# The decay operand of the scans read from PSUM instead of SBUF, in a four-layer residual stack

## The edit

The 16 decays of a partition are copied by ScalarE once a lane and block into 16 columns of the lane's PSUM bank, behind the 256 columns that the mixes write. The scans read their decay column from there. The mix of trace d waits for the scans of trace d-1 where it waited for their product, and the first mix waits for the copy.

```diff
-SIDE_ACT = (["x_hi", "ctx_hi", "h1", "soma", "mod", "gate"] + ...
+SIDE_ACT = (["x_hi", "ctx_hi", "h1", "soma", "mod", "gate", "alpha"] + ...
...
@@ tensor, side(b, s, j)
                     if d == 0:
-                        pe.wait_ge(l_act[s], act_at(b, "gate"))
+                        pe.wait_ge(l_act[s], act_at(b, "alpha"))
...
                     else:
-                        pe.wait_ge(l_dve[s], dve_at(b, f"mul{d - 1}"))
+                        pe.wait_ge(l_dve[s], dve_at(b, f"scan{d - 1}"))
...
                 elif j == 27:
-                    pe.wait_ge(l_dve[s], dve_at(b, f"mul{ND - 1}" if b == 0 else "t_lo"))
+                    pe.wait_ge(l_dve[s], dve_at(b, f"scan{ND - 1}" if b == 0 else "t_lo"))
@@ scalar, side(b, s, j), after the gate's tanh
+                    if b == 0:
+                        act.wait_ge(su_dve, su(SETUP_DVE, "alpha"))
+                    act.wait_ge(l_act[s], act_at(b, "gate"))
+                    activate(ps[:, S:S + ND], alpha[:, 0:ND], ACT.Copy).then_inc(l_act[s], 1)
@@ vector, side(b, s, j)
                     mine(f"mul{d}")
+                    if d == 0:
+                        dve.wait_ge(l_act[s], act_at(b, "alpha"))
                     for h in range(DH):
-                        last = V.tensor_tensor_scan(tr[:, h, :], alpha[:, d:d + 1].broadcast_to([P, S]),
+                        last = V.tensor_tensor_scan(tr[:, h, :], ps[:, S + d:S + d + 1].broadcast_to([P, S]),
                                                     tr[:, h, :], 0.0, ALU.mult, ALU.add)
```

More of the change, by code:

```diff
@@ L169 @@
            + ["tgate", "proj", "var", "attn", "score", "xT", "probT", "pooled"])
-SIDE_ACT = (["x_hi", "ctx_hi", "h1", "soma", "mod", "gate"] + [f"w{d}" for d in range(ND)]
+SIDE_ACT = (["x_hi", "ctx_hi", "h1", "soma", "mod", "gate", "alpha"] + [f"w{d}" for d in range(ND)]
             + ["t_hi", "tgate", "p_hi", "cen", "sq", "q_hi", "std", "attn", "exp", "xT", "probT"])
```

## The computation

```python
def causal_ema(b, tau_raw):                     # along the positions
    alpha = jnp.exp(-jax.nn.softplus(tau_raw))
    def step(h, bt):
        h = alpha * h + bt
        return (h, h)
    ...
ctx = causal_ema(x, tau_ctx)
wg = sigmoid(concat([x, ctx]) @ Wg.T + bg)
gated = x * wg
mod = 0.5 + sigmoid(gelu(x @ Wn1.T + bn1) @ Wn2.T + bn2)          # 16 values a position
traces = vmap(lambda tau, m: causal_ema(gated * m[..., None], tau))(tau_raws, mod)   # 16 traces
temporal = einsum('dbtc,dc->btc', traces, softmax(blend, 0))
out = (gelu(x @ Wsoma.T + bsoma) * sigmoid(temporal @ Wtemp.T + btemp)) @ Wout.T
x = x + layernorm(out)
x = x + pooled_attention(x)
x = x + (1 - sg) * experts(x) + sg * shared(x)
x = x + head(x)
```

## Where the time went without the edit

| | |
|---|---|
| median of 3 runs | 3145.71 us (3137.66 to 3146.37) |
| profiled execution: time, span | 3139.24 us, 3137.3 us |
| busy: PE, DVE, ACT, POOL | 2929.3, 1960.2, 1661.5, 1223.9 us |
| DVE busy from 0 to 80 us, from 80 to 150 us | 64.07, 59.06 us |
| scans L876 from 0 to 80 us, from 80 to 150 us | 36.56 us for 36, 33.77 us for 30 |
| PE busy from 0 to 80 us, from 80 to 150 us | 29.01, 22.10 us |
| PE busy, each 500 us from 500, 1000, 1500, 2000 us | 459.18, 483.23, 493.83, 495.30 us |
| granted TensorE clock, mean of the span | 0.972 |

### One profiled run, no edit

One profiled execution on the slowest core, in us unless ns is written; L12 is line 12 of the kernel. 1 busy time (PEld: TensorE's weight loads), 2 busy tenths in 40 slices (PEclk: granted clock), 3 DMA queues, 4 the chain that ended last, 5 costly groups with the idle time before them and its releaser, 6 DMA issues.

```text
span 3137.3 us, 36776 instructions
## 1 busy us (share of the span) xinstructions
PE 2929.3 (93%) x13102; PEld 2339.7 (75%) x13102; DVE 1960.2 (62%) x2695; ACT 1661.5 (53%) x2954; POOL 1223.9 (39%) x900
## 2 busy tenths in 40 slices
PE   3398998999898989999999999999999999999998
PEld 2276776778677768787877778787787888888887
DVE  7858869786966675747576475755667443333343
ACT  3355565666554665554564556554565445333454
POOL 2324434443544343524344254433444333333333
PEclk6699999999999999999999999999999999999999
DMA  1112222222211131111131112111121112111131
GB/s 56 59 54 71 74 79 66 75 86 80 74 46 44 41 106 36 46 49 41 43 89 44 41 45 77 41 46 41 41 87 52 51 43 80 54 58 51 44 118 41
DMA packets 75943, 185.96 MB, mean 59 GB/s; under 512 B 9320, under 2 KB 22000, under 8 KB 75760
## 3 DMA queue, kind: packets, MB, share of 16 engines
q1 hardware_dynamic: 74480, 179.41, 19.1%
q0 software_dynamic: 1280, 4.20, 0.4%
HBM read 179.38 MB, written 4.19 MB: 59 GB/s over the span
## 4 chain that ended last, share of the span: by engine, by line
PE 72%; DVE 16%; issue 6%; ACT 4%; POOL 0%; DMA 0%; DVEq 0%; ACTq 0%; SPq 0%; POOLq 0%
PE bank L412 16%; PE bank L413 15%; PE bank L414 15%; PE ps_out L412 8%; PE ps_out L414 7%; PE ps_out L413 7%; DVE trace L876 5%; DVE w_lo L948 3%; DVE trace L873 2%; DVE hid L972 1%; PE bank L470 1%; PE bank L405 1%; DVE acc L986 1%; ACT w_hi L695 1%; ACT L726 1%
## 5 line engine op out<-in xcount | busy, mean ns | idle before, releaser
L1043 POOL TENSOR_TENSOR hid_lo<-hid,hid_hi 128x512 fp32r<-128x512 f32 x640 | 851.1, 1330 | 1809.6 <-ACT hid_hi L735 1809.4
L412 PE MATMUL bank<-res_lo,w_hi 128*128 128x512 f32 x2432 | 982.3, 404 | 14.2 <-DVE hid L972 6.6
L413 PE MATMUL bank<-res_hi,w_lo 128*128 128x512 f32 x2432 | 955.1, 393 | 0.0
L414 PE MATMUL bank<-res_hi,w_hi 128*128 128x512 f32 x2432 | 955.1, 393 | 0.0
L972 DVE TENSOR_TENSOR hid<-hid,bank 128x512 f32<-128x512 f32 x576 | 391.5, 680 | 652.4 <-PE bank L414 542.8
L948 DVE TENSOR_TENSOR w_lo<-w_raw,w_hi 128x768 fp32r<-128x768 f32 (+2 forms) x520 | 487.8, 938 | 377.7 <-ACT w_hi L695 319.9
L726 ACT ACTIVATE hid<-bank 128x512 f32<-128x512 f32 x576 | 342.4, 595 | 554.9 <-PE bank L414 553.6
L412 PEld LDWEIGHTS bank<-res_lo,w_hi 128*128 128x128 f32 x2432 | 461.1, 190 | 135.8 <-issue 27.3
L695 ACT ACTIVATE w_hi<-w_raw 128x768 fp32r<-128x768 f32 x392 | 330.6, 844 | 422.3 <-PE ps_out L414 418.1
L412 PE MATMUL ps_out<-hid_lo,w_hi 128*128 128x512 f32 (+1 forms) x1344 | 513.6, 382 | 30.3 <-DVE acc L986 29.4
L414 PEld LDWEIGHTS bank<-res_hi,w_hi 128*128 128x128 f32 x2432 | 460.4, 189 | 101.1
(11 more groups left out here) (165 smaller groups left out, 1933.3 us busy)
## 6 DMA issues: line engine op xcount, KB each, us to landing
w_raw<-in_chunks SPq DMA_DIRECT2D x392, 384.0 KB
w_raw<-in_head_chunks SPq DMA_DIRECT2D x64, 224.0 KB
x_in<-in_xT SPq DMA_DIRECT2D x16, 256.0 KB, 3.4
out_yT<-acc SPq DMA_DIRECT2D x8, 512.0 KB, 3.0
acc<-in_sidew SPq DMA_DIRECT2D x2, 512.0 KB, 6.0
acc<-in_masks SPq DMA_DIRECT2D x1, 512.0 KB
acc<-in_sidew SPq DMA_DIRECT2D x1, 320.0 KB, 4.7
we_in<-in_we_rows,ex_row POOLq DMA_INDIRECT x16, 4.6
```

What stands on the lines that cost most here:

```text
L412: mm(out, wh, xl, start=start and i == 0, stop=False, skip_group_check=not lone)
L413: mm(out, wl, xh, start=False, stop=False, skip_group_check=not lone)
L414: last = mm(out, wh, xh, start=False, stop=end, skip_group_check=not lone)
L1043: nc.gpsimd.tensor_tensor(hid_lo[i % DEPTH][:], hid[i % 3][:], f(hid_hi[i % DEPTH][:]), ALU.subtract).then_inc(s_hlo, 1)
```

## Expected

VectorE was taken to bound the first 150 us, TensorE nearly all the rest. 3145.7 - 28 (lead-in) + 1 (copies) - 20 (TensorE's waits) + 15 (later mixes) gave about 3114 us, range 3088 to 3140.

## Timing with the edit

Run time went down by 2.6%.

The changed kernel takes 3060.88 us, median of 4 runs (3059.0 to 3062.24); the kernel before took 3145.81 us over its 4. The ratio is 0.9735, 95% interval 0.9718 to 0.9752, a gain of 85 us. The profiled execution took 3062.24 us with a span of 3060.4 us. Over all its executions here the kernel before took 3137.66 to 3148.68 us, up to 3142 us at a mean granted TensorE clock of 0.971 or 0.972 and from 3144 us at 0.967 to 0.970; its profiled execution, 3139.24 us at 0.972, is one of the shorter ones, so the two traces differ by 76.9 us of span and not by 85.

What follows compares the result with a forecast made beforehand.

Steps and rivals of the forecast that it cites:

- What bounds each part: Whole kernel: VectorE sets the pace in the first 150 us; afterwards TensorE is nearly always busy and VectorE matters through its waits.
- The short scan with a PSUM operand: Scans: with the decay in PSUM they keep their short length, a pair 1.27 us instead of 2.29 us beside GpSimd.
- The lead-in, 28 us less and 1 us for the copies: Block 0's start: less-stretched scans save 28 us (at most 33), ScalarE's copies cost about 1 us, the later mix nothing.
- The woven part, 20 us of TensorE's waits saved: After the lead-in: TensorE's waits for VectorE shrink by some 20 us.
- mostly off the path: Woven part: VectorE loses over 100 us of busy time, most of it not on the path that sets the time.
- The later mix, 15 us given back: Woven part: mixes wait for scans 1.3 us later; some 15 to 20 more or longer waits give back 15 us.
- The way to the other side: Woven part: in-order TensorE stalls at 60 mixes, 1.3 us longer each, 78 us, giving about 3197 us; slower had chance 0.08.

## Review

### Why the prediction was right about the scans and wrong about the woven part

The measured 3060.88 us lies below the predicted range of 3088 to 3140 us; the gain was 85 us where 32 were forecast.

**Main cause.** The kernel is 85 us faster because a scan with one PSUM and one SBUF operand no longer waits for GpSimd. Between the two profiled executions the gain is 76.9 us of span: 27.6 us in the lead-in (up to block 0's first `acc`) and 48.8 us in the woven part (from there to the last mix of block 7). The 512 scans took 499.2 us before (up to 1808 ns each) and 325.1 us after (662 to 692 ns each). Before, 203 of them took over 720 ns, and every one of these had started while GpSimd was running and ended 0.54 to 0.55 us after a GpSimd instruction did. With decays left in SBUF and GpSimd's additions cut to 8 of 256 positions, the 64 scans of block 0, the first block of batch rows, took 664 to 692 ns as well, so what stretched them was GpSimd's instruction. The Trainium skill, SBUF — State Buffer, section Who interferes with whom, says that a VectorE instruction with two SBUF inputs contends with a GpSimd instruction that reads SBUF, and that one with at most one SBUF input, outside the two-port modes, does not; the same page's section Summary: rules for kernel authors adds that the second of the two to issue waits until the first has finished. The trace agrees: 203 of the 207 scans that started beside a running GpSimd instruction were held up, and one that had started first kept its length.

**What bounds each part: right.** In the lead-in nothing hides VectorE's work and VectorE sets the pace: from one lane's pair of scans to the other's it was 2.90 us before and 1.88 us after. In the woven part TensorE bounds: it was busy for 2163.8 of 2258.1 us before.

**The short scan with a PSUM operand: right.** It was inferred from the product, which reads one SBUF and one PSUM operand and stayed within 622 to 689 ns, also in the 99 cases of 256 that ran beside GpSimd for more than 0.2 us.

**The lead-in, 28 us less and 1 us for the copies: right.** Block 0's first `acc` came at 136.6 instead of 164.2 us, 27.6 us earlier. With the change confined to block 0 the whole kernel gained 30 us (25 us between the profiled executions). A mix is the small matmul ahead of each product; that it now waits for the scans of the trace before, and not for their product, is hidden by the other lane's work there: alone it moved the first `acc` by 1.5 us.

**The woven part, 20 us of TensorE's waits saved: this step failed.** The prediction took VectorE's lost time there as "mostly off the path" and gave the 20 us without working them out; its only row on waits was the 30.1 us at the mixes. The woven part's scans lost 144 us to GpSimd (446.9 us before, 303.1 us after), and about half of that was on the path: in the chain that ended last of the woven part, scans fell from 4.9% of 2258 us to 1.7% of 2209 us, from about 111 to 38 us. TensorE waits for VectorE at many places there (mixes, `acc`, `one_lo`, `two_lo`, `hid`), 93.2 us in all before and 53.5 us after. A kernel with the later mix alone took 3168.8 us; with the PSUM decays added it is 3060.9 us. Of these 108 us (106 between the profiled executions) the lead-in is 29, and the woven part is 77: nearly four times the term.

**The later mix, 15 us given back: right in sign, too small.** Without the PSUM decays the later wait of the mixes cost 23 us (37 us with the additions cut), and the wait at the mixes rose from 30.1 to 82.6 us. The prediction added new waits to those of before, but the short scans also remove waits at the mixes: after the whole change the total is 30.3 us. Net, the woven part ran 48.8 us shorter, where the prediction's two terms left 5. Of the 48.8, 39.7 us are waits for VectorE that are gone. The other 8.9 us had no term in the prediction: the same matmuls were busy for less time, and TensorE's granted clock stood at its lower level, 1.2 GHz, for 34 us of the woven part where it had been 51 us. That the shorter waits kept the clock up is argued from this and was not tried by itself.

**The way to the other side** (60 mixes waiting 1.3 us longer each, 78 us, about 3197 us) named a real cost and made it too large. With the later mix alone 59 mixes waited, 52.5 us longer in all, but waits elsewhere shrank and the time grew by 23 us.

**Why the mix must wait at all.** The decay column lies in the bank that the next mix writes. The Trainium skill, PSUM — Partial Sum Buffer, section PSUM bank collisions raise a hardware error, says that two engines in one bank and quadrant at the same time collide even at different columns. No run here shows that; every kernel kept them apart.

### What to carry to other kernels

Where VectorE and GpSimd work side by side, compare the shortest and the longest of one VectorE instruction at a fixed shape. A spread like 655 to 1808 ns for an operation with two SBUF inputs, beside one like 622 to 689 ns for an operation with a PSUM input, points at time that moving one operand to PSUM can give back, even a small repeated one.

To price it on a kernel that TensorE bounds, add up all of TensorE's waits for that engine, and not those of the edited line alone: here 93.2 us against 30.1 us. And price the ordering that the new place forces by itself: here it cost 23 us alone, and the PSUM decays on top of it gained 108 us. With GpSimd's additions cut, the two were 37 and 44 us, and the change was worth only 7 us.

### What the runs showed of the hardware that was not expected

- A scan of 128x256 fp32 takes the same time with its decay in PSUM as in SBUF with GpSimd out of the way: 662 to 692 ns against 664 to 692 ns. The repeated read of one PSUM word costs nothing visible.
- An operand repeated from one column counts in this as a full SBUF input: the scans' only second input was 4 bytes a partition, and a pair still went from 1.27 to 2.29 us.
- What decides is which instruction started first. In the trace of before 207 scans started beside a running GpSimd instruction, and 203 of them were long; the 70 that were running when one started stayed at 693 ns or less.
- GpSimd loses time in it too: its full additions averaged 1514 ns before and 1394 ns after. The 97 that started inside a scan took 1667 ns in the median before, and the 56 such after took 1266 ns.
- Something is still paid beside the scans: with the PSUM decays, cutting the additions brought 26 us more (3060.9 to 3034.5 us). How much of it is other VectorE instructions with two SBUF operands, and how much GpSimd's own shorter work, was not tried.
